# Items of a fused transformer layer spread more evenly over the steps of its attention loop

### What is the reference?

```python
def reference(x, Wqkv, bqkv, Wo, bo, gamma, beta, w1, b1, w2, b2):    # x: (4, 4096, 1024)
    def attn(x):                                   # H = 16 heads, D = 64
        qkv = (x @ Wqkv + bqkv).reshape(B, S, 3, H, D)
        q, k, v = transpose(qkv, (2, 0, 3, 1, 4))
        q, k = apply_rope(q, cos, sin), apply_rope(k, cos, sin)
        w = softmax(einsum('bhqd,bhkd->bhqk', q, k) / sqrt(D))
        out = einsum('bhqk,bhkd->bhqd', w, v).reshape(B, S, 1024) @ Wo + bo
        return layernorm(x + out) * gamma + beta
    def ffn(x):
        return gelu(x @ w1 + b1) @ w2 + b2         # w1: (1024, 4096), exact gelu
    x = x + attn(layernorm(x))
    return x + ffn(layernorm(x))
```

### What was edited?

The blocks from pair 2 on go by quarters. Of each group 1 to 3 only the keys and the first chunk of queries are projected in the group's stage; the nine other query items come behind the last keys, with weights kept in the tiles of two vectors, which are loaded later. In 14 of the 32 blocks the cycles are three, of 10, 12 and 10 steps, with items in eight parts; elsewhere they stay four of eight steps with six parts. The maximum that guards the exponentials is taken for the first quarter and for all quarters of a group apart (seven guards instead of four). An item's successive parts keep the last orientation, so that it waits only before every second part, and a PV group begins in the orientation in which the one before ended, without its wait for that one. The casts of the weights are spread over more steps, O items may follow each other in successive cycles, and an O's transposes come 17 steps or more after its start, at the end of a cycle, where they came after 23.

```diff
@@ -27,9 +27,7 @@
 BLOCKS = ([(p, qi) for p in (0, 1) for qi in range(4)]
-          + [(2, 0), (2, 1), (3, 0), (3, 1)] + [(p, 0) for p in range(4, 8)]
-          + [(p, 1) for p in range(4, 8)]
-          + [(p, qi) for qi in (2, 3) for p in range(2, 8)])
+          + [(p, qi) for qi in range(4) for p in range(2, 8)])
 NSTEP = len(BLOCKS) * KC
 RING = 8
...
@@ -47,7 +45,7 @@
             loads.append((g, vv, c))
             values = []
             for sec in range(2):
-                if sec == 0 or c < 4:
+                if sec == 0 or c < (1 if g else 4):
                     items.append(("R", ld, len(its)))
                     its.append((sec, g, c))
                 if vv is not None:
...
@@ -56,6 +54,13 @@
                         items.append(values.pop())
             items += values
         ends.append(len(items))
+    for groups in ((1,), (2, 3)):
+        for c in range(1, 4):
+            for g in groups:
+                items.append(("R", len(loads), len(its)))
+                its.append((1, g, c))
+            loads.append((None, None, c))
+    ends.append(len(items))
     return items, its, loads, ends
...
@@ -69,23 +74,54 @@
              for ld in range(len(LOADS))]
+def layout():
+
+    plain, wide = tuple(range(8)), tuple(range(10))
+    shapes = {4: [plain] * 4, 3: [wide, wide[:4] + (10, 11) + wide[4:], wide]}
+    place, start, last, n = {}, [-5], [7], 3
+    for k, t in enumerate(plain):
+        place[k - 5] = (0, t)
+    for j in range(len(BLOCKS) + 2):
+        for shape in shapes[3 if j in THREE else 4]:
+            for k, t in enumerate(shape):
+                place[n + k] = (len(start), t)
+            start.append(n)
+            last.append(shape[-1])
+            n += len(shape)
+    return place, start, last
+
+
+THREE = {11, 12, 13, 14, 15, 16, 17, 18, 19, 20, 22, 23, 24, 26}
+PLACE, START, LAST = layout()
+
+
+def step_of(c, t):
+
+    return next(n for n in range(START[c], START[c] + 12) if PLACE[n] == (c, t))
+
+
+def turned_at(c):
+
+    return next(START[x] - 1 for x in range(c + 1, len(START)) if START[x] - 1 >= START[c] + 17)
+
+
 def later_items():
     items, cycles = [], {}
     done = [KC * (1 + max(j for j, b in enumerate(BLOCKS) if b[1] == q)) for q in range(3)]
     at_o, left, last_o, o, f = {}, 48, -9, 0, 0
-    for c in range(1 + NBASE - ENDS[0], NSTEP // 8):
-        first = 8 * c - 5
-        gap = 1 if o in (1, 3, 9, 11) else 2
-        if o < 12 and first >= done[o // 4] + 38 and c >= last_o + gap:
+    for c in range(1 + NBASE - ENDS[0], len(START)):
+        first = START[c]
+        if first + 5 > NSTEP:
+            break
+        ready = f < 48 and 4 * (f // 16) + 3 in at_o and first > turned_at(
+            at_o[4 * (f // 16) + 3])
+        gap = 1 if o in (1, 3, 5, 7, 9, 11) or not ready else 2
+        if o < 12 and first >= done[o // 4] + 35 and c >= last_o + gap:
             cycles[c] = len(items)
             items.append(("O", None, o))
             at_o[o], last_o, o = c, c, o + 1
-        elif f < 48 and 4 * (f // 16) + 3 in at_o and c >= at_o[4 * (f // 16) + 3] + 3:
+        elif ready:
             cycles[c] = len(items)
             items.append(("F", None, f))
             f += 1
...
@@ -124,25 +160,56 @@
             for ld in range(len(LOADS))]
 GROUP_ITS = [[it for it, x in enumerate(ITS) if x[1] == g] for g in range(4)]
+
+GUARDED = ([GROUP_ITS[0]] + [[it for it in GROUP_ITS[g] if ITS[it][0] == 0 or ITS[it][2] == 0]
+                             for g in range(1, 4)] + GROUP_ITS[1:])
+GUARD_OF = {its[-1]: gi for gi, its in enumerate(GUARDED)}
+COLUMN = {it: 12 * g + k for g in range(4) for k, it in enumerate(GROUP_ITS[g])}
+
+
+def guard_of(p, qi):
+
+    return p // 2 if p < 2 or qi == 0 else 3 + p // 2
+
+
 LAST_V = [max(i for i, x in enumerate(ITEMS) if x[0] == "V" and LOADS[x[1]][1] == vv)
           for vv in range(2)]
-PART_DC = [(0, 1, 2), (0, 1, 2), (3, 4, 5), (3, 4, 5), (6, 7), (6, 7)]
+PART_DC = {6: [(0, 1, 2), (0, 1, 2), (3, 4, 5), (3, 4, 5), (6, 7), (6, 7)],
+           8: [(2 * (k // 2), 2 * (k // 2) + 1) for k in range(8)]}
+PARTS = {ENDS[0] + c - 1: LAST[c] - 1 for c in range(1, 1 + NBASE - ENDS[0])}
+PARTS.update({i: LAST[c] - 1 for c, i in CYCLES.items()})
+
+
+def products():
+
+    plan, x, n = {}, -8, -5
+    while x < NSTEP:
+        c, t = PLACE[n]
+        if LAST[c] == 7:
+            many = {0: 1, 2: 1, 4: 2, 6: 4}[t]
+            if x % KC == 0 and t <= 2:
+                many = t
+        else:
+            many = {0: 2, 2: 1, 4: 2, 6: 1, 8: 4, 10: 2}[t]
+            if t == 0 and x % KC == 0:
+                many = 0
+            elif t in (2, 6) and START[c] % KC == 3:
+                many = 2
+        for half in range(2):
+            plan[n + half] = ([y for y in range(x, x + many) if 0 <= y < NSTEP], half)
+        x, n = x + many, n + 2
+    return plan
+
+
+PRODUCTS = products()
 def pv_steps(n):
-    t = (n + 5) % 8
-    first, many = n - (3, 4, 4, 5, 5, 6, 5, 6)[t], (1, 1, 2, 4)[t // 2]
-    if t < 2 and first % KC == 0:
-        many = 0
-    if 2 <= t < 4 and first % KC == 1:
-        first, many = first - 1, 2
-    return [x for x in range(first, first + many) if 0 <= x < NSTEP], t % 2
+    return PRODUCTS.get(n, ([], 0))
 def schedule():
...
@@ -197,21 +264,26 @@
     ev += [("G", it, 0) for it in late] + [("N", 0, 0)]
     at, due, guard, rope, then, mid, rest = ENDS[0], {}, {}, [], {}, {}, []
     for c in sorted(CYCLES):
-        first, i = 8 * c - 5, CYCLES[c]
+        first, i = START[c], CYCLES[c]
+        base = step_of(c, LAST[c] - 2) - 5
         what, x = ITEMS[i][0], ITEMS[i][2]
         if what == "O":
             for kind, n in (("X", -22), ("XA", -14), ("AT", -11), ("L1", 7), ("R2", 9),
                             ("L2", 9), ("M3", 12), ("R3", 14), ("L3", 15), ("X1", 17)):
-                then.setdefault(first + n, []).append((kind, x, 0))
-            mid.setdefault(first + 23, []).append(("TT", x, 0))
+                then.setdefault((base if n > 0 else first) + n, []).append((kind, x, 0))
+            mid.setdefault(turned_at(c), []).append(("TT", x, 0))
         else:
             if x + 2 < 48 and x + 2 not in OUTSIDE[2:]:
-                then.setdefault(first + 6, []).append(("WL", x + 2, 0))
-            then.setdefault(first + 9, []).append(("FS", x, 0))
-    start = 8 * min(c for c in CYCLES if ITEMS[CYCLES[c]][0] == "F") - 5
+                then.setdefault(base + 6, []).append(("WL", x + 2, 0))
+            then.setdefault(base + 9, []).append(("FS", x, 0))
+    start = START[min(c for c in CYCLES if ITEMS[CYCLES[c]][0] == "F")]
     then.setdefault(start - 20, []).extend([("WL", 0, 0), ("WL", 1, 0)])
     for part in range(7):
-        then.setdefault(8 * (2 + NBASE - ENDS[0]) + 8 * part, []).append(("W0", part, 0))
+        then.setdefault(START[1 + NBASE - ENDS[0]] + 4 * part, []).append(("W0", part, 0))
+    for part in range(36):
+        then.setdefault(40 + 10 * part, []).append(("C", part, 0))
+    for part in range(32):
+        then.setdefault(512 + 8 * part, []).append(("C", 36 + part, 0))
     for o, n in ((12, -90), (13, -74), (14, -58)):
         then.setdefault(NSTEP + n, []).extend([("X", o, 0), ("XA", o, 0)])
     for r in range(4):
...
@@ -226,30 +298,26 @@
     then.setdefault(NSTEP - 4, []).extend([("PL", 0, 0), ("PL", 1, 0)])
     then.setdefault(NSTEP, []).extend([("WL", f, 0) for f in OUTSIDE[2:4]])
     for n in range(NSTEP + 48):
-        c, t = divmod(n + 5, 8)
+        c, t = PLACE[n]
         j, kc = divmod(n, KC)
         if n < NSTEP:
             ev.append(("S", n, 0))
             ev += mid.pop(n, [])
             if kc == 8 and j + 1 < len(BLOCKS):
                 ev.append(("Q", j + 1, 0))
-        if t == 6:
+        if t == LAST[c] - 1:
             for it in due.pop(c, ()):
                 ev.append(("G", it, 0))
-                if it == GROUP_ITS[ITS[it][1]][-1]:
-                    guard.setdefault(c + (1 if ITS[it][1] == 3 else 2), []).append(ITS[it][1])
+                if it in GUARD_OF:
+                    guard.setdefault(c + (1 if GUARD_OF[it] == 3 else 2), []).append(GUARD_OF[it])
         for it in [x for x, m in rope if m == n]:
             ev += [("K", it, 0), ("D", it, 0)]
-        if t in (2, 6) and 13 <= c < 31:
-            ev.append(("C", 2 * (c - 13) + (t == 6), 0))
-        if t == 3 and 61 <= c < 93:
-            ev.append(("C", c - 25, 0))
-        if c in CYCLES and t < 6:
+        if c in CYCLES and t < LAST[c] - 1:
             ev.append(("I", CYCLES[c], t))
-        if t < 6 and n >= 3 and at < NBASE:
+        if t < LAST[c] - 1 and n >= 3 and at < NBASE:
             ev.append(("I", at, t))
-            if t == 5:
+            if t == LAST[c] - 2:
                 if ITEMS[at][0] == "R":
                     rope.append((ITEMS[at][2], n + 5))
                     rest.append(at)
...
@@ -263,7 +331,7 @@
         for j in range(max(0, n // KC - 2), min(n // KC, len(BLOCKS))):
```

(94 more changed lines are left out.)

### Where does the old version spend its time?

One profiled execution on the slowest core, in us unless ns is written; L12 is line 12 of the kernel. 1 busy time (PEld: TensorE's weight loads), 2 busy tenths in 40 slices (PEclk: granted clock), 3 DMA queues, 4 the chain that ended last, 5 costly groups with the idle time before them and its releaser, 6 DMA issues.

```text
span 1676.1 us, 35901 instructions; the slowest of 8 cores (1662.8 to 1676.1 us)
## 1 busy us (share of the span) xinstructions
PE 1563.0 (93%) x11876; PEld 785.3 (47%) x11876; DVE 652.9 (39%) x913; ACT 1267.5 (76%) x1288; POOL 432.7 (26%) x420
## 2 busy tenths in 40 slices
PE   3898999898999999788999999999999989999997
PEld 1443555454555554333445554555555434444443
DVE  3895577444443666100542354221632123410001
ACT  3464999798999999999999998999999933350210
POOL 0564243243311243003301421001424031032101
PEclk9999999999999999999999999999999999999999
DMA  9987665989822344324547764435566587593512
GB/s 225 285 227 195 179 155 146 150 125 134 141 89 80 118 132 122 86 58 87 132 97 185 182 154 132 139 122 174 151 198 220 182 263 244 170 301 124 164 38 76
DMA packets 140556, 259.10 MB, mean 155 GB/s; under 512 B 41824, under 2 KB 84960, under 8 KB 136288
## 3 DMA queue, kind: packets, MB, share of 16 engines
q1 hardware_dynamic: 97472, 168.70, 33.4%
q0 software_dynamic: 42912, 88.09, 24.1%
HBM read 214.52 MB, written 77.73 MB: 174 GB/s over the span
## 4 chain that ended last, share of the span: by engine, by line
PE 68%; ACT 11%; DMA 8%; issue 6%; DVE 6%; SPq 1%; ACTq 0%; DVEq 0%; POOL 0%; POOLq 0%
PE ps L1051 19%; PE ps L984 19%; PE ps L1077 12%; ACT ring L1202 10%; PE ps L1024 9%; PE ps L1121 3%; DMA wbuf<-wv 3%; PE ps L974 2%; DMA rec_s<-rec 1%; DMA recb<-rec_s 1%; DMA csn<-pre_s 1%; SPq L800 1%; DMA pre_s<-csn 1%; PE ps L1095 1%; PE ps L997 1%
## 5 line engine op out<-in xcount | busy, mean ns | idle before, releaser
L1202 ACT ACTIVATE ring<-ps,negB_t 128x1024 bf16<-128x1024 f32 x1024 | 1097.3, 1118 | 80.6 <-PE ps L1024 63.9
L1051 PE MATMUL ps<-ring,v_tm 64*65 64x512 bf16 x4096 | 623.6, 378 | 1.1 <-ACT ring L1202 0.5
L1024 PE MATMUL ps<-qao,k_fm 64*128 64x512 bf16 x2048 | 414.6, 379 | 36.6 <-ACT ring L1202 35.5
L1051 PEld LDWEIGHTS ps<-ring,v_tm 64*65 64x65 bf16 x4096 | 245.6, 107 | 220.9 <-issue 94.2
L1024 PEld LDWEIGHTS ps<-qao,k_fm 64*128 64x128 bf16 x2048 | 126.1, 94 | 167.0 <-issue 100.0
L984 PE MATMUL ps<-k_fm,wbuf 64*128 64x512 bf16 x1376 | 198.8, 379 | 3.3 <-DVE csn L1363 3.1
L1363 DVE COPY csn<-ps 128x1024 f32<-128x1024 f32 x48 | 58.8, 1225 | 244.4 <-PE ps L984 233.3
L671 POOL TENSOR_TENSOR sq_t<-stg 128x512 bf16<-128x512 bf16 x48 | 54.4, 1133 | 241.3 <-DVE stg L1265 238.8
L984 PEld LDWEIGHTS ps<-k_fm,wbuf 64*128 64x128 bf16 x1376 | 80.9, 94 | 71.6 <-issue 37.3
L1461 DVE TENSOR_TENSOR pvcb<-ps,pvcb 128x1024 f32<-128x1024 f32 x8 | 9.8, 1222 | 214.5 <-PE ps L1077 193.4
L1250 DVE TENSOR_SCALAR rope_t<-ps,bkq_s 128x512 f32<-128x512 f32 x36 | 27.2, 755 | 141.8 <-PE ps L984 141.7
(11 more groups left out here) (168 smaller groups left out, 1778.2 us busy)
## 6 DMA issues: line engine op xcount, KB each, us to landing
wbuf<-w1b_s SPq DMA_DIRECT2D x54, 512.0 KB, 4.4
pre_s<-csn SPq DMA_DIRECT2D x48, 512.0 KB, 5.2
lnT<-ln_s POOLq DMA_DIRECT2D x20, 1024.0 KB, 6.0
k_fm<-pre_s SPq DMA_DIRECT2D x27, 512.0 KB, 6.8
k_fm<-x SPq DMA_DIRECT2D x24, 512.0 KB, 12.3
csn<-pre_s SPq DMA_DIRECT2D x21, 512.0 KB, 8.2
csn<-csk SPq DMA_DIRECT2D x32, 256.0 KB, 3.0
csn<-snk SPq DMA_DIRECT2D x32, 256.0 KB, 4.1
```

The costliest lines, as they stand in the source:

```text
L1024: last = tensor.matmul(ps[:, b:b + 512], k_fm[half, p * S + kc * 128:p * S + kc * 128 + 128], q_t[half, (j % 2) * 512:(j % 2) * 512 + 512] ...
L1051: last = tensor.matmul(pv_b[hh][0:65, :], v_tm[half, v0:v0 + 65], ring[half, r0:r0 + 512], start=(kc == 0 and k == 0), stop=(kc == KC - 1 ...
L1202: scalar.activation(ring[:, (n % RING) * 1024:(n % RING) * 1024 + 1024], ps[:, b:b + 1024], AF.Exp, bias=negB_t[:, p:p + 1], scale=0.125). ...
```

### How long did it take before?

| | before |
|---|---|
| time, median of 3 (lowest to highest) | 1672.92 us (1672.41 to 1675.97) |
| the profiled execution's own time | 1677.59 us |
| its span (slowest core, core 5) | 1676.1 us |
| spans of the eight cores | 1662.8 to 1676.1 us |
| granted TensorE clock, mean of a core | 0.984 to 0.990 |
| TensorE matmul busy | 1563.0 us (93%) |
| ScalarE busy | 1267.5 us (76%), of it 1097.3 us in the 1024 exponentials |
| VectorE busy | 652.9 us (39%) |
| GpSimd busy | 432.7 us (26%) |
| chain that ended last | TensorE 68%, ScalarE 11%, DMA 8%, issue 6%, VectorE 6% |

### Faster or slower?

New time over old: 0.990, so faster.

| | before | changed |
|---|---|---|
| time of the undisturbed executions | 1670.78 to 1675.97 us | 1654.41 and 1658.60 us |
| ratio to before, 95% interval | | 0.990 (0.987 to 0.993) |
| the profiled execution's own time | 1677.59 us | 1654.41 us |
| spans of the eight cores | 1662.8 to 1676.1 us | 1647.0 to 1652.8 us |
| loop, first to last exponential, mean of the cores | 1170.5 us | 1154.1 us |

The account below looks back on a forecast made before the run. TensorE was taken to bound the dense cycles and ScalarE the empty ones. Savings of 46 + 5 + 4 + 7 us, less 6 us for new waits, make 56 us: 1617 us forecast, range 1593 to 1652 us.

Parts of the forecast that it names:

- levelling: Loop behind 573 us: spreading TensorE's items over nearly empty cycles brings 678 steps from 769 to 723 us, 46 us less.
- clean rates: Loop behind 573 us: 448 steps at 1.05 us and 230 at 1.10 us, against a mean of 1.13 us.
- new waits: In the loop: output items that follow each other, with transposes sooner after them, were to cost 6 us.
- the starting figure: Loop behind 573 us: the 678 steps were taken to last 769 us before the change.
- one of two 0.40 us waits: Cycle ends: kept orientations remove one exposed wait per cycle, some 5 us over 44 cycles ahead of the wide ones.
- The casts: Ahead of the wide cycles: 79 steps at DMA share 0.93 lost about 8 us; thinner casts give back half, 4 us.
- Two whole items fewer: Behind the loop: two items fewer save 7 us, as 80 matmuls of five items take 17.8 us.
- The other side: Transposes, guards or uneven wide cycles stall TensorE's queue, twelve output items at some 6 us each: about 1690 us; slower 0.06.

### Why the forecast had the direction and not the size

- **The main cause.** The 17 us that were gained are as much as the kept orientations give alone, in the kernel before (0.989 of the time before, against 0.990 with the whole change); levelling, from which the forecast took 46 of its 56 us, only pays for the time that the other parts cost. The forecast missed this because it compared clean rates after the change with a mean before it that held waits. Its rates held: quiet wide blocks (32 steps in three cycles) run at 33.1 us (1.03 us a step, 1.05 forecast), dense ones (four cycles of eight steps, each with an item) at 35.1 us (1.10, as forecast). But the stretch behind block 10 was to fall by 46 us, and it fell by 14.3 us, from 757.1 to 742.8 us. With ten blocks at 33.1 us, seven dense ones at 35.1 us, and 35.8, 34.9, 34.7 and 33.3 us for the four that still hold query items or empty cycles (the first as measured with the casts moved, the third and fourth with four guards), the 21 blocks would take 715 us, what the forecast says for 672 steps (723 x 672 / 678 = 717 us). The other 27 us are what holds TensorE up beyond these rates, and the forecast had set 6 us for it, as new waits. This term of the sum was mis-sized: 27 instead of 6. That is 21 of the 39 us missing from the forecast (56 - 17). Of the others about 7 lie in the first eleven blocks, 5 behind the loop, and 5 in the starting figure: 769 us was the slowest core's, and the mean of the cores, 757.1 us for 672 steps, is 764 us for 678.
- **What the 27 us are.** Four guards instead of seven took 3.4 us from block 13 and 1.5 us from block 15: about 5 us are the late guards, each of which holds TensorE's next item until VectorE has made the bound. About 21 us lie in blocks 15, 16, 21, 22, 27 and 28, where the twelve output items are normalised and transposed. With the items spaced apart the nine blocks around them fell only from 328.5 to 325.2 us, so nearly all of this is their price and not that of their order. Not all of it is waiting. The transposes are matmuls, eight for an item; in the changed kernel those of ten items took TensorE 6.4 us, some 0.6 us an item:

```profile
L992 PE MATMUL ps<-ident_b,rope_t 128*128 128x128 bf16 x80 | 6.4, 228 | 3.6 <-DVE rope_t L1402 2.9 <-DVE csn L1457 0.7
```

  For twelve items that is about 7 us of TensorE's own work, for which the forecast had no term. The other 14 us are time in which TensorE stands idle in these six blocks, beyond its idle time in quiet ones (mean of the cores), half of it in block 16. Most of the price was there before: in the kernel before with kept orientations, blocks 18 to 29 hold 16 us above dense blocks at 35.1 us (37.0, 35.5, 35.3, 38.2, 40.1, 35.7, 38.9, 35.7 us in the blocks concerned). In the mean of 1.13 us a step it could not be seen, and the clean rates dropped it.
- **What the gain comes from.** That one of two 0.40 us waits goes from each dense cycle was right: a cycle fell from 8.88 to 8.75 us. The forecast gave it 5 us and only ahead of the wide cycles. Kept orientations alone, in the kernel before, gave a ratio of 0.989 (0.981 to 0.998), the loop 14.6 us shorter; all of the change gave 0.990 (0.987 to 0.993), 16.4 us. The rest of the change nets about 2 us in the loop. It is not idle: without wide cycles the changed kernel took 1.006 of the time before and its blocks 11 to 31 took 25 us more. Moved queries, three more guards, denser output items, three more feed-forward items inside (work taken from behind the loop) and the new places of the casts cost some 26 us together (loop 1181.9 against 1155.9 us), and levelling gives 28 us back (1181.9 to 1154.1 us). 15 of the 25 us lie in the nine blocks with output items, where cycles of eight steps make the items collide, so levelling's worth depends on what it stands beside. What the orientations give inside the changed kernel was not measured apart.
- **The casts.** Spread thinner they were to give 4 us back in the first blocks, half of some 8 us that 79 steps in 100 us had lost; at the dense rate of 1.09 us a step those steps lost 14 us. The stall of block 4 did go (43.8 to 36.0 us), and that of block 6 (39.1 to 35.6 us), but blocks 1 and 2 rose from 37.0 us each to 39.4 and 41.2 us and blocks 9 and 10 by 5.1 us; the first eleven blocks together fell by 2.1 us, where 5 + 4 us were forecast. With the first 36 casts between steps 70 and 262 blocks 1 and 2 fell to 36.9 and 37.9 us and block 3 rose to 39.3 us, and to 41.7 us in a second kernel with the casts there. So the stall comes about where the casts begin: in blocks 1 and 2 with the first cast at step 40 (block 1), in block 3 with step 70 (block 2), in block 4 of the kernel before with step 101 (block 3). In each the chain is the same: the broadcast of the reciprocal sums lands late, VectorE waits for it (3.58 us in the changed kernel, 8.05 us with the casts begun later and four guards, 7.14 us in the kernel before), and what stands behind it in VectorE's order comes late, above all the copy that frees the value banks, for which TensorE waited 3.63 and 8.11 us in the first two. The row of the kernel before:

```profile
316.76 1.22 DVE L1452 TENSOR_TENSOR qao<-pvcb,recb 64x1024 bf16<-64x1024 f32 x1 [7.14 <-DMA recb<-rec_s]
```

  The Trainium skill, "TensorE: Matmul & The Clock Gate", section "Architectural detail: the array is 16× 32×32, not 1× 128×128", says that VectorE takes its queue strictly in order and that TensorE can pull weight loads ahead of running matmuls. The changed kernel's trace agrees on both: the copy ran at 247.81 us, behind the late product of 245.83 us, and the weight loads of a value group begin at 755.16 us, while score matmuls that began at 755.06 us still run (0.39 us). What the DMA load would have to be for no stall, and whether block 3 would stay quiet with casts begun later, was not tried. Block 9 is not the casts' doing: it kept 39.9 us when they moved, and its trace shows TensorE 2.27 us idle behind a guard that falls on the end of a block. No run moved that guard.
- **Behind the loop.** Two whole items fewer were to save 7 us, their time on TensorE. That time did go (17.4 to 10.6 us, mean of the cores), but the stretch fell by only 1.9 us (337.0 to 335.1 us), as TensorE's idle time in it rose from 13.3 to 17.2 us: 11.1 us for ScalarE instead of 9.2, 4.5 us for DMA loads instead of 2.4. Part of the wait for ScalarE stands at the first activations of the feed-forward network, which the items ahead of them cover:

```profile
1339.60 3.33 PE L1170 MATMUL ps<-v_tm,ring 128*128 128x512 bf16 x8 [2.86 <-ACT ring L1306]
```

  The kernel with two items there took 333.4 us, those with three 330.6 to 335.1 us, those with five 336.3 and 337.0 us, the one with six 341.9 us: about 2 us an item, with a spread as large between kernels of the same count.
- **The other side.** That transposes, guards and uneven cycles stall TensorE's ordered queue was named as the strongest way to a slower kernel, at 6 us an output item. Much of that happened, at about 1.75 us an item (21 / 12), of which 0.6 us are the transposes themselves.

### What carries over to other kernels?

A mean that contains waits must not be set against clean rates: take the quiet rate of both kernels, list the waits and the small pieces of work (here the transposes) on each side as rows of their own, and carry those that the change does not remove into the sum. Where three engines keep fixed orders, filling empty slots of one gives back the rate and can take away the slack in which the waits of the others were hidden. When a change has several parts, price each by the stretch that it acts in: here one of the smallest edits, fewer waits in each cycle, was alone worth as much as the whole.

### What did the runs show of the hardware?

After a wait of TensorE the granted clock sometimes fell and sometimes did not. Windows of the changed kernel around two guards' waits of 2.27 and 2.64 us (stretch, busy of TensorE, its weight loads, VectorE, ScalarE and GpSimd, clock, DMA share, GB/s):

```profile
503.00:506.00 3.00, 2.67 (x14) 1.09 (x16) 2.90 (x5) 0.62 (x1) 0.00 (x0) 0.50 0.91 150
653.00:656.00 3.00, 1.96 (x18) 0.99 (x20) 2.90 (x6) 0.99 (x1) 0.00 (x0) 1.00 0.12 29
```

In the first the clock is 0.50, the lower of its two levels (1.2 of 2.4 GHz), and six matmuls of an item take 1.47 us instead of 0.84 us (at 495.15 us); in the second, after a longer wait, it is 1.00. Ahead of both TensorE was in a stream without other idle time, of dense cycles in the first and of wide ones in the second. The two waits stand on all eight cores with the same lengths (within 0.01 us), yet the clock fell during or just behind the first on three cores, and the second on six. So neither the length of the wait nor the kind of cycle alone decides it; what does is open.
